# A graph kernel's message stage: two of eight tiles gathered by TensorE from one-hots, destination one-hots made on ScalarE

## Chip, cores and metric

One core of one Trainium2 chip runs the whole program. The metric is the time of one execution on the device in microseconds (us); of several executions the median counts.

## The reference

Four graph layers in a row work on 3125 nodes of 64 features and 103125 edges sorted by destination. The change touches only the last one, which computes for every edge a message, sums the messages by destination, and takes the mean:

```
edge_in = jnp.concatenate([edge_feat, hid[src]], axis=1)
msg = jax.nn.relu(edge_in @ W1 + b1)
msg_sum = jax.ops.segment_sum(msg, dst, num_segments=N_NODES)
cnt = jax.ops.segment_sum(jnp.ones((msg.shape[0],), dtype=msg.dtype), dst, num_segments=N_NODES)
reduced = msg_sum / jnp.maximum(cnt, 1.0)[:, None]
```

Since `edge_in @ W1` is `edge_feat @ W1[:64] + hid[src] @ W1[64:]`, the kernel forms the second product once for each node (a table of 3200 rows of 64, `g_t` in DRAM, with the bias added) and gathers its rows for the edges.

## The kernel before

The program is a row of stages with a barrier between them: tables, dense weights, the hops of layer 0, layer 1, attention over the edges, its node part, then `stage_messages` and `stage_output`. Only `stage_messages` matters here, at about 3200 to 4264 us of the span. The stage before it (`stage_nodes`) leaves the table both in SBUF (`gt`, 128 partitions x 25 chunks x 64 columns) and in DRAM (`g_t`).

The edges are cut into 403 tiles of 256 (`T1`), each tile into two halves of 128. Because the edges are sorted by destination, a tile meets few blocks of 64 destinations; the 451 pairs of a tile and a block (`V2`) are called visits. Each engine has its program written out, with semaphores between the engines.

- SyncE (L1587) loads a tile's edge features, transposed, 64 KB, into one of eight buffers.
- POOL (L1595) issues for each tile two indirect DMAs, one for each half, that fetch the 128 table rows of the half's sources into one of eight buffers. It may not start tile t before VectorE has added tile t - 8.
- PE, step i: the tile's product of edge features and W1 (L1609, two f32 matmuls, four instructions), then visit i - 2 (L1618, again two matmuls and four instructions): a one-hot of the destinations times the tile's messages, summed into PSUM. The slot of the visit's tile is worked out from packed words by PE's own register instructions (`own.slot`), with a load of new words every eight visits. Before tile i PE waits for the addition of tile i - 2.
- VectorE, step i: adds product and gathered rows (L1642), adds the sum of visit i - 3 to the block in SBUF (L1648), and makes the two halves of the one-hot of visit i + 1 (L1653).
- ScalarE (L1628): Relu of the sum, as the messages.

```python
wait(po, added, t - R + 1)
for s in range(2):
    po.indirect_dma_start(G[t % R][:, s, :], None, g_t..., bass.IndirectOffsetOnAxis(ap=m.src2[:, s, t:t + 1], axis=0))
```

After the last tile 48 visits are left over (the loop on PE runs to V2 + 2), then the output stage divides by the counts and multiplies with the second weight.

Of the kernel before, what the change touches and what calls it, by code (L numbers as in the profile page):

```python
# [20 lines left out]
NCH = 25  # L21
# [6 lines left out]
TE = 256  # L28
T1 = -(-EDGES // TE)
# [26 lines left out]
BD = 64  # L56
J2 = NDST // BD
JN = 2 * NCH
JPAD = 64
V2 = T1 + J2 - 1  # L60
# [4 lines left out]
R = 8  # L65
RT = 64
# [103 lines left out]
def stage_tables(nc, m, last0, last, dst, src, w):  # L170
# [4 lines left out]
    with ExitStack() as ctx:  # L175
        sem = lambda n: ctx.enter_context(nc.semaphore(n))
# [27 lines left out]
        wmax, wall = take(1), take(1)  # L204
        wexp = take(1).bitcast(I32)
# [4 lines left out]
        s_pool = sem("tab_pool"); s_src = sem("tab_src"); s_wmax = sem("tab_wmax"); s_wall = sem("tab_wall")  # L210
# [21 lines left out]
        @block.gpsimd  # L232
        def _(po):
            po.iota(iotaI, pattern=[[1, V0P]], base=0, channel_multiplier=0).then_inc(s_iota, 1)
            for s in schemes:
                po.iota(s["tI"], pattern=[[P, s["C"]]], base=0, channel_multiplier=1).then_inc(s_iota, 1)
            po.memset(m.ident[:, :], 0.0).then_inc(s_pool, 1)
            po.wait_ge(s_pool, 1)
            po.affine_select(out=m.ident[:, :], in_=m.ident[:, :], compare_op=ALU.not_equal, fill=1.0, base=0,
                             pattern=[[-1, P]], channel_multiplier=1).then_inc(s_iota, 1)  # L240

            po.wait_ge(s_tcs, 1)
            for a, arr in enumerate((tiles(dst, TB), tiles(src, TB), tiles(w, TB))):
# [9 lines left out]
            po.partition_all_reduce(wall, wmax, P, bass.bass_isa.ReduceOp.max).then_inc(s_wall, 1)  # L253

        @block.tensor
        def _(pe):
# [32 lines left out]
        def _(dve):  # L289
            chain = m.dve_step.on(dve)  # L290
# [5 lines left out]
            for s in schemes:  # L296
# [4 lines left out]
                for c in range(s["C"]):  # L301
                    ins = dve.tensor_scalar(s["cmp"][:, c, :], iotaF[:, 0:s["VP"]], s["end"][:, c:c + 1], None, ALU.is_gt)
# [62 lines left out]
            chain(dve.tensor_copy(m.tab(ROW), rowT[:, 0:VT]))  # L365


            dve.wait_ge(s_wall, 1)
# [746 lines left out]
def wait(eng, sem, n):  # L1115

    if not isinstance(n, int) or n > 0:
        eng.wait_ge(sem, n)
# [438 lines left out]
def stage_messages(nc, m, keep, w1, efT, g_t):  # L1557

    with ExitStack() as ctx:
        sem = lambda n: ctx.enter_context(nc.semaphore(n))  # L1560
        take = Take(m.big)
        halves = lambda a: a.rearrange("p (s c) -> p s c", s=2)
        acc = keep["acc3"]
        take.at = keep["end"]
        w_e = take(D, D)
        G = [halves(take(2 * D)) for _ in range(R)]
        ef = [take(TE, D) for _ in range(R)]
        M = take(RT * 2 * MW).rearrange("p (t s c) -> p t s c", t=RT, s=2)
        oh = [halves(take(2 * BD)) for _ in range(4)]
        T = [halves(take(2 * D)) for _ in range(4)]  # L1570
        psM = [halves(m.PB[0][:, 0:2 * D]), halves(m.PB[1][:, 0:2 * D])]
# [5 lines left out]
        oh_ready = sem("ms_oh")  # L1577
        summed = sem("ms_A")
        acc_ready = sem("ms_acc")
        block = ctx.enter_context(nc.Block())  # L1580
# [9 lines left out]
        def _(po):  # L1590
            po.wait_ge(init, 1)
            for t in range(T1):
                wait(po, added, t - R + 1)
                for s in range(2):
                    po.indirect_dma_start(G[t % R][:, s, :], None, g_t.rearrange("a p c -> (a p) c"), bass.IndirectOffsetOnAxis(  # L1595
                        ap=m.src2[:, s, t:t + 1], axis=0)).then_inc(m.landed_g[t % R], 16)

        @block.tensor
        def _(pe):
            pe.wait_ge(init, 1)  # L1600
            pe.wait_ge(s_in, 16)
            own = Blocks(nc, m, mybir.EngineType.PE)
            for i in range(V2 + 2):
                t = i
                if t < T1:
                    pe.wait_ge(m.landed_e[t % R], before(t) + landed(t))
                    wait(pe, added, t - 1)
                    for s in range(2):
                        ins = pe.matmul(psM[t % 2][:, s, :], ef[t % R][:, s * P:(s + 1) * P], w_e, start=(s == 0), stop=(s == 1))  # L1609
# [12 lines left out]
        @block.scalar  # L1622
        def _(act):
            act.wait_ge(init, 1)
            for t in range(T1):
                act.wait_ge(added, t + 1)
                wait(act, summed, t - RT + J2)
                nc.scalar.activation(M[:, t % RT, :, 0:D], T[t % 4], ACT.Relu).then_inc(m_ready, 1)  # L1628

        @block.vector  # L1630
        def _(dve):
            dve.memset(M[:, :, :, D:], 1.0)
            dve.memset(acc, 0.0).then_inc(init, 1)
            dve.wait_ge(init, 1)
            own = Blocks(nc, m, mybir.EngineType.DVE)
            for i in range(-1, V2 + 3):
                t = i
                if 0 <= t < T1:
                    dve.wait_ge(m_done, t + 1)
                    dve.wait_ge(m.landed_g[t % R], 2 * before(t) + landed(t, 2))  # L1640
                    wait(dve, m_ready, t - 3)
                    dve.tensor_tensor(T[t % 4], psM[t % 2], G[t % R], ALU.add).then_inc(added, 1)  # L1642
# [6 lines left out]
                v = i + 1  # L1649
                if v < V2:  # L1650
                    wait(dve, summed, v - 3)
                    for s in range(2):
                        ins = dve.tensor_scalar(oh[v % 4][:, s, :], m.iotaH[:, 0:BD], m.rel2[:, s, v:v + 1], None, ALU.is_equal)  # L1653
                    ins.then_inc(oh_ready, 1)


def stage_output(nc, m, keep, w2, b2, out):
# [64 lines left out]
def build(nc, last0, last, x, src, dst, w, ea, efT, L0_gnn_W, L0_gnn_b, L1_gnn_W1, L1_gnn_b1, L1_gnn_W2, L1_gnn_b2, L1_gnn_W3,  # L1722
# [4 lines left out]
    with ExitStack() as ctx:  # L1727
# [19 lines left out]
        stage_messages(nc, m, keep, L3_gnn_W1[0:D, :], efT, g_t)  # L1747
        stage_output(nc, m, keep, L3_gnn_W2, L3_gnn_b2, out)


# [35 lines left out]
```

## Time and profile before

| | us |
|---|---|
| median of 3 runs | 4325.3 (4322.21 to 4327.46) |
| the profiled execution | 4315.32 |
| its span, first to last instruction | 4313.5 |
| message stage, first gather to last | 3204.8 to 4209.8 |
| visits without a tile | 4212 to 4264 |

In the rows below a time is in us unless it is called ns. A group of instructions gives line, engine, operation, what it writes and reads with the shape, and the count; then its busy time in us, the mean of one in ns, and the idle time of the engine just before it with what ended most of that. "issue" is time in which an engine waited for nothing that the profile shows. PE is TensorE's matmul, PEld its weight load, DVE VectorE, ACT ScalarE, POOL GpSimd, SP SyncE. PEclk is the share of TensorE's full clock that was granted.

### The profile page before, as it was taken

The numbers are of one execution on the slowest core, as the hardware profiler recorded it, in microseconds if no ns is written. First come the engines' busy times: TensorE is split into PE (matmuls) and PEld (weight loads), VectorE is DVE, ScalarE is ACT, GpSimd is POOL, SyncE is SP. The second block draws the span as 40 slices with busy tenths as digits, with TensorE's granted clock in tenths as the row PEclk, the third lists the DMA queues.
The fourth block names the chain that finished last, engine by engine and source line by source line (L and its number), as shares of the span: only waits on it lengthen the run. The fifth ranks groups of instructions, "written<-read, shape, count | busy, mean of one in ns | idle before, by whom it ended". The sixth has DMA issues, their size and how long they took to land. (4 is left out here: it accounts for less than half of the span.)

```text
span 4313.5 us, 77204 instructions
## 1 busy us (share of the span) xinstructions
PE 3220.9 (75%) x17068; PEld 2196.1 (51%) x17069; DVE 1953.8 (45%) x6431; ACT 1183.6 (27%) x2939; POOL 1602.6 (37%) x1778
## 2 busy tenths in 40 slices
PE   1676666777999799966888787878666666666667
PEld 1344344444555333324666666666555555555555
DVE  4555555545666200025555555556533333333333
ACT  0455555540000000003444444444311111111110
POOL 3000000000000000005777777774027777777770
PEclk6787878779999899987888889899755555555555
DMA  0111111112333577733333233232012222222210
GB/s 28 44 47 47 47 49 49 47 48 61 100 91 115 199 290 273 274 108 85 67 67 68 67 67 68 67 68 54 16 27 54 53 54 54 53 54 53 54 50 11
DMA packets 418788, 337.62 MB, mean 78 GB/s; under 512 B 175992, under 2 KB 392088, under 8 KB 418488
## 3 DMA queue, kind: packets, MB, share of 16 engines
q1 hardware_dynamic: 362536, 277.79, 20.6%
q0 software_dynamic: 52736, 55.42, 5.5%
q8 instruction: 139, 2.28, 0.2%
q14 instruction: 161, 1.32, 0.1%
q10 hardware_dynamic: 3216, 0.82, 0.1%
HBM read 287.96 MB, written 45.86 MB: 77 GB/s over the span
## 5 line engine op out<-in xcount | busy, mean ns | idle before, releaser
L1595 POOL DMA_INDIRECT big<-message_table,src x806 | 760.6, 944 | 474.4 <-issue 244.5
L1332 POOL DMA_INDIRECT big<-row_table,src x806 | 761.5, 945 | 307.5 <-issue 226.5
L1609 PE MATMUL banks<-big 64*128 64x64 f32 x1612 | 437.1, 424 | 290.6 <-DVE big L1642 279.2
L481 PE MATMUL banks<-work 128*128 128x226 f16 x1197 | 383.5, 320 | 256.3 <-DVE work L449 229.1
L1609 PEld LDWEIGHTS banks<-big 64*128 64x128 f32 x1612 | 372.6, 319 | 353.0 <-issue 336.6
L994 PE MATMUL banks<-big,work 128*64 128x512 f32 (+1 forms) x1050 | 402.2, 543 | 27.9 <-DMA big<-weights_dense 27.9
L1357 PE MATMUL banks<-big 97*128 x902 | 352.2, 476 | 86.1 <-issue 82.2
L833 PE MATMUL banks<-big,work 128*128 128x512 f16 (+1 forms) x1750 | 347.8, 356 | 33.4 <-DVE work L932 17.4
L1628 ACT ACTIVATE big<-big 128x128 f32<-128x128 f32 x403 | 125.2, 311 | 895.9 <-DVE big L1642 892.1
L1642 DVE TENSOR_TENSOR big<-banks,big 128x128 f32<-128x128 f32 x403 | 117.4, 291 | 550.0 <-PE banks L1609 315.9
L1422 DVE TENSOR_REDUCE big<-banks 128x1 f32<-128x256 f32 x451 | 190.8, 423 | 383.6 <-PE banks L1357 379.2
L482 PE MATMUL banks<-work 128*128 128x200 f16 x1197 | 363.9, 304 | 0.0
L483 PE MATMUL banks<-work 128*128 128x200 f16 x1197 | 357.0, 298 | 0.0
L1618 PE MATMUL banks<-big 128*64 x1804 | 312.6, 328 | 55.7 <-issue 43.2
L481 PEld LDWEIGHTS banks<-work 128*128 128x128 f16 x1197 | 130.6, 109 | 434.8 <-issue 408.5
L1177 POOL MEMSET big<- 32x6400 f32 x1 | 5.4, 5426 | 913.5 <-POOLq L946 913.5
L426 POOL COPY work<-work 128x100 f16<-128x100 f16 x120 | 35.6, 298 | 788.5 <-DVE work L449 771.4
L512 ACT ACTIVATE work<-banks,scales 128x800 f32<-128x800 f32 x196 | 181.5, 926 | 422.8 <-PE banks L483 416.8
L1373 PE MATMUL banks<-big 128*128 x1804 | 293.3, 290 | 0.0
L1618 PEld LDWEIGHTS banks<-big 128*64 128x64 f32 x1804 | 228.0, 216 | 115.4 <-issue 74.2
L994 PEld LDWEIGHTS banks<-big,work 128*64 128x64 f32 x1050 | 131.6, 138 | 283.8 <-issue 282.7
L444 DVE TENSOR_TENSOR work<-iotaH,work 128x1280 f16<-128x1280 f16 x120 | 99.0, 825 | 387.4 <-PE banks L483 387.3
(281 smaller groups left out, 5161.9 us busy)
## 6 DMA issues: line engine op xcount, KB each, us to landing
big<-weights_dense SPq DMA_DIRECT2D x18, 6400.0 KB, 20.2
weights_dense<-work SPq DMA_DIRECT2D x196, 200.0 KB, 1.9
work<-weights_dense SPq DMA_DIRECT2D x196, 200.0 KB, 2.6
big<-q_table SPq DMA_DIRECT2D x451, 64.0 KB
big<-in_efT SPq DMA_DIRECT2D x403, 64.0 KB
big<-in_ea SPq DMA_DIRECT2D x403, 32.0 KB
big<-row_table,src POOLq DMA_INDIRECT x806
big<-message_table,src POOLq DMA_INDIRECT x806
```

The lines of the kernel that those rows point to most:

```text
L481: pe.matmul(to(CW, CW + CAW), rows[:, 0, t, :], cols[:, t, :], start=False, stop=True, skip_group_check=True)
L482: pe.matmul(to(0, CW), rows[:, 1, t, :], cols[:, t, 0:CW], start=False, stop=True, skip_group_check=True)
L483: pe.matmul(to(0, CW), rows[:, 2, t, :], cols[:, t, 0:CW], start=False, stop=True, skip_group_check=True).then_inc(vis_done, 1)
L833: ins = pe.matmul(m.PB[c % 4][:, 0:width(c)], z[k][:, a, :, :], counts[:, a, c * DC:c * DC + width(c)], start=(a == 0), stop=(a == NCH - 1))
L994: ins = pe.matmul(out, lhsT(a), st[buffer(c)][:, 0:n // BW, a * BW:(a + 1) * BW], start=(a == 0), stop=False)
L1332: po.indirect_dma_start(rows[:, t % RT, s, 0:D], None, x_t.rearrange("a p c -> (a p) c"), bass.IndirectOffsetOnAxis(ap=m.src2[:, s, t:t + ...
L1357: pe.matmul(psS[v % 2], qT[v % R][0:XW, :], XF[0:XW, bass.ds(slot, 1), :].rearrange("p t e -> p (t e)"), start=False, stop=True).then_inc( ...
L1373: ins = pe.matmul(psA[v % 2], PT[v % 2][:, s * P:(s + 1) * P], rows[:, bass.ds(slot, 1), s, :].rearrange("p t c -> p (t c)"), start=(s == ...
L1422: dve.tensor_reduce(rm[s3], psS[i % 2], op=ALU.max, axis=X, negate=True).then_inc(s_small, 1)
L1595: po.indirect_dma_start(G[t % R][:, s, :], None, g_t.rearrange("a p c -> (a p) c"), bass.IndirectOffsetOnAxis(ap=m.src2[:, s, t:t + 1], ax ...
L1609: ins = pe.matmul(psM[t % 2][:, s, :], ef[t % R][:, s * P:(s + 1) * P], w_e, start=(s == 0), stop=(s == 1))
L1618: ins = pe.matmul(psA[v % 4], oh[v % 4][:, s, :], M[:, bass.ds(slot, 1), s, :].rearrange("p t c -> p (t c)"), start=(s == 0), stop=(s == 1))
```

## The change

Tiles 6 and 7 of every eight, from tile 14 on and up to tile 399, are no longer gathered by POOL. For such a pair of tiles (512 edges, a chain), SyncE loads their source numbers onto all 128 partitions (256 KB), ScalarE turns them into f16 keys relative to the partition, and VectorE makes for each of the table's 25 chunks of 128 nodes a one-hot of 128 x 512 f16. PE multiplies it with that chunk of the table, kept in SBUF in two f16 parts (high and low, 128 columns together, as the weights; the one-hot's 512 columns move), and sums over the chunks in a bank of PSUM. ScalarE copies the sum, 128 x 512, to SBUF as f16 (`hT`), and PE adds both parts to the tile's product by one more matmul for each half, with an identity twice above itself (`comb`). ScalarE then takes the Relu straight from PSUM with a scale that undoes the table's scaling. The table is split once, by VectorE in step 3, after a maximum over all partitions by POOL. The 25 chunk matmuls of a chain are spread over eight steps, three or four in each, from three steps before the chain's group of eight; the one-hots are made two steps ahead of that, into 32 buffers.

The destination one-hots move from VectorE to ScalarE: |rel - iota| for each half (Abs), then 1 - that (Relu).

One semaphore of the first stage is merged with another. The core of the diff of `stage_messages`:

```diff
+GP = 8
+HOT = 32
+def on_pe(t):
+    return t >= GP and t % GP >= GP - 2 and t - t % GP + GP <= T1
+def pool_tiles(t):
+    return sum(not on_pe(u) for u in range(t))
+def chains():
+    return [t for t in range(0, T1, GP) if on_pe(t + GP - 2)]
+def chunks_of_step(i):
+    return [(q, a) for q, t in enumerate(chains()) for u in range(GP) if i == t - 3 + u for a in range(u * NCH // GP, (u + 1) * NCH // GP)]
...
+        hot = [take(TE).bitcast(F16) for _ in range(HOT)]
+        keyI = [take(2 * TE).bitcast(I32) for _ in range(2)]
+        hT = [take(TE).bitcast(F16) for _ in range(2)]
+        psH = [m.PB[6], m.PB[7]]
...
         @block.sync
+                if t % GP == 0 and on_pe(t + 2 * GP - 2):
+                    q = chains().index(t + GP)
+                    wait(sp, key_ready, q - 1)
+                    edges = src[(t + 2 * GP - 2) * TE:(t + 2 * GP) * TE]
+                    sp.dma_start(keyI[q % 2], edges.partition_broadcast(P)).then_inc(m.landed_q[q % 2], 16)
...
         @block.gpsimd
+                if on_pe(t):
+                    continue
+                wait(po, added, n - R + 1)
...
+                if n == 2:
+                    po.wait_ge(s_max, 1)
+                    po.partition_all_reduce(gall, gmax, P, bass.bass_isa.ReduceOp.max).then_inc(s_max, 1)
...
         @block.tensor
+                        if on_pe(t):
+                            q = chains().index(t - t % GP)
+                            pe.wait_ge(h_copied, q + 1)
+                            e = (t % GP - (GP - 2)) * TE + s * P
+                            pe.matmul(psM[t % 2][:, s, :], ef[t % R][:, s * P:(s + 1) * P], w_s, start=(s == 0), stop=False)
+                            ins = pe.matmul(psM[t % 2][:, s, :], hT[q % 2][:, e:e + P], comb, start=False, stop=(s == 1))
...
+                for q, a in chunks_of_step(i):
+                    n = q * NCH + a
+                    if a == 0:
+                        pe.wait_ge(s_max, 3)
+                        wait(pe, h_copied, q - 1)
+                    pe.wait_ge(hot_ready, n + 1)
+                    pe.matmul(psH[q % 2], table[:, a, :, :].rearrange("p s d -> p (s d)"), hot[n % HOT],
+                              start=(a == 0), stop=(a == NCH - 1)).then_inc(hot_used, 1)
...
         @block.scalar
+                if t % GP == 2 and on_pe(t + GP + 4):
+                    nc.scalar.activation(key[q % 2], keyI[q % 2], ACT.Identity, bias=down).then_inc(key_ready, 1)
+                if on_pe(t + 1) and t % GP == GP - 3:
+                    act.wait_ge(hot_used, NCH * (q + 1))
+                    nc.scalar.copy(hT[q % 2], psH[q % 2]).then_inc(h_copied, 1)
...
+                    if on_pe(t):
+                        ins = nc.scalar.activation(M[:, t % RT, :, 0:D], psM[t % 2], ACT.Relu, scale=m.unscale)
...
+                    for s in range(2):
+                        ins = nc.scalar.activation(away[v % 2][:, s, :], m.iotaH[:, 0:BD], ACT.Abs, bias=m.rel2[:, s, v:v + 1], scale=-1.0)
...
+                    nc.scalar.activation(oh[v % 4], away[v % 2], ACT.Relu, bias=1.0, scale=-1.0).then_inc(oh_ready, 1)
...
         @block.vector
+                for q, a in chunks_of_step(i + 2):
+                    wait(dve, hot_used, n - HOT + 1)
+                    dve.tensor_scalar(hot[n % HOT], key[q % 2], float(P * a - CENTER), None, ALU.is_equal).then_inc(hot_ready, 1)
-                        ins = dve.tensor_scalar(oh[v % 4][:, s, :], m.iotaH[:, 0:BD], m.rel2[:, s, v:v + 1], None, ALU.is_equal)
```

## Rows read from the trace of the kernel before

**Rows 1.** The page, part 2: TensorE's granted clock in 40 slices

```profile
PEclk6787878779999899987888889899755555555555
```

**Rows 2.** Message stage, 3210 to 4205 us, grouped by shape

```profile
L1595 POOL DMA_INDIRECT big<-message_table,src x798 | 753.0, 944 | 243.2 <-issue 242.3 <-DVE big L1642 0.9
L1609 PE MATMUL banks<-big 64*128 64x64 f32 x1593 | 432.3, 424 | 275.9 <-DVE big L1642 275.1
...
L1618 PE MATMUL banks<-big 128*64 x1596 | 276.7, 328 | 36.8 <-issue 35.2 <-ACT big L1628 0.8 <-DVE big L1653 0.8
...
L1653 DVE TENSOR_SCALAR big<-iotaH,rel 128x64 f32<-128x64 f16 x796 | 198.8, 313 | 0.9 <-issue 0.5 <-PE banks L1618 0.2
L1628 ACT ACTIVATE big<-big 128x128 f32<-128x128 f32 x398 | 123.7, 311 | 870.0 <-DVE big L1642 866.2 <-PE banks L1618 3.8
L1642 DVE TENSOR_TENSOR big<-banks,big 128x128 f32<-128x128 f32 x399 | 116.3, 291 | 541.7 <-PE banks L1609 314.4 <-issue 207.5 <-DMA big<-message_table,src 19.5
L1648 DVE TENSOR_TENSOR big<-big,banks 64x65 f32 x396 | 85.1, 215 | 83.6 <-issue 60.3 <-PE banks L1618 2.3
```

**Rows 3.** One line alone: POOL's gather in the message stage

```profile
L1595 POOL DMA_INDIRECT big<-message_table,src x806: 940/944/1021, 3204.8 to 4209.8; - x162
...
  issue: 244.5, 802
```

**Rows 4.** Stretches: length, busy PE PEld DVE ACT POOL, clock, DMA share, GB/s

```profile
1233.80:1237.20 3.40, 3.40 (x9) 1.21 (x8) 1.90 (x3) 0.00 (x0) 0.00 (x0) 0.51 0.69 194
1240.00:1243.00 3.00, 3.00 (x20) 1.92 (x20) 1.79 (x6) 0.58 (x1) 0.00 (x0) 1.00 0.00 0
2000.00:2970.00 970.00, 778.84 (x4664) 631.79 (x4664) 538.32 (x2722) 465.29 (x1556) 733.14 (x778) 0.89 0.30 67
...
3125.00:3150.00 25.00, 19.39 (x83) 15.87 (x83) 6.42 (x9) 6.61 (x10) 0.00 (x0) 0.50 0.00 0
3210.00:4210.00 1000.00, 684.95 (x3205) 572.53 (x3204) 371.24 (x1598) 124.30 (x400) 755.85 (x802) 0.50 0.20 53
```

**Rows 5.** Timeline of one tile: start, us, engine, line, operation

```profile
3703.38 1.09 PE L1609 MATMUL banks<-big 64*128 64x64 f32 x4 [0.82 <-DVE big L1642]
...
3704.39 0.69 PE L1618 MATMUL banks<-big 128*64 x4
```

**Rows 6.** Timeline, hops of layer 0, columns as in rows 5

```profile
1234.31 0.15 PEld L833 LDWEIGHTS banks<-big,work 128*128 128x128 f16 x1 [0.28 <-issue]
...
1236.45 0.15 PEld L833 LDWEIGHTS banks<-big,work 128*128 128x128 f16 x1 [0.28 <-issue]
...
1241.07 2.10 PE L833 MATMUL banks<-big,work 128*128 128x512 f16 x9
```

**Rows 7.** One line alone: POOL's gather in the edge stage

```profile
L1332 POOL DMA_INDIRECT big<-row_table,src x806: 940/944/1215, 1968.9 to 2974.9; - x162
...
  PE banks L1346: 14.0, 46
  PE banks L1373: 4.9, 16
```

**Rows 8.** Last visits, 4212 to 4264 us, grouped by shape

```profile
L1618 PE MATMUL banks<-big 128*64 x199 | 34.4, 327 | 16.9 <-issue 7.3 <-DVE big L1653 6.5 <-ACT big L1628 1.5
...
L1653 DVE TENSOR_SCALAR big<-iotaH,rel 128x64 f32<-128x64 f16 x96 | 19.4, 240 | 0.1
```

**Rows 9.** Nearest operations, whole span, grouped by shape

```profile
L1403 DVE COPY big<-iotaH 128x64 f16<-128x64 f16 x2 | 0.2, 160 | 0.0
...
L302 DVE TENSOR_SCALAR big<-big 128x512 bf16<-128x512 f32 x4 | 1.7, 483 | 0.0
...
L1394 ACT ACTIVATE big<-big 128x1 f32<-128x1 f32 x451 | 91.5, 203 | 270.6 <-DVE big L1433 243.6 <-issue 14.4 <-PE banks L1365 12.4
...
L859 ACT COPY work<-banks 128x512 f32<-128x512 f32 x60 | 35.1, 585 | 380.1 <-PE banks L833 380.1
...
L707 POOL PARTITION_ALL_REDUCE colsN<-colsN x1 | 2.3, 2306 | 63.5 <-DVE colsN L736 63.5
```

More of the change, by code:

```diff
@@ L1564, in stage_messages @@
         take.at = keep["end"]
+        gt = take(NCH * D)
         w_e = take(D, D)
+        w_s = take(D, D)
         G = [halves(take(2 * D)) for _ in range(R)]
@@ L1569, in stage_messages @@
         oh = [halves(take(2 * BD)) for _ in range(4)]
+        away = [halves(take(2 * BD)) for _ in range(2)]
         T = [halves(take(2 * D)) for _ in range(4)]
+        table = take(NCH * D).bitcast(F16).rearrange("p (a s d) -> p a s d", a=NCH, s=2)
+        comb = take(D // 2).bitcast(F16)
+        hot = [take(TE).bitcast(F16) for _ in range(HOT)]
+        keyI = [take(2 * TE).bitcast(I32) for _ in range(2)]
+        key = [take(TE).bitcast(F16) for _ in range(2)]
+        hT = [take(TE).bitcast(F16) for _ in range(2)]
+        down, downI = take(1), take(1).bitcast(I32)
+        gmax, gall = take(1), take(1)
+        wexp = take(1).bitcast(I32)
         psM = [halves(m.PB[0][:, 0:2 * D]), halves(m.PB[1][:, 0:2 * D])]
         psA = [m.PB[2 + i][0:BD, 0:MW] for i in range(4)]
+        psH = [m.PB[6], m.PB[7]]
         init = sem("ms_init"); s_in = sem("ms_in")
@@ L1577, in stage_messages @@
         oh_ready = sem("ms_oh")
+        away_ready = sem("ms_away")
         summed = sem("ms_A")
         acc_ready = sem("ms_acc")
+        key_ready = sem("ms_key")
+        hot_ready = sem("ms_hot")
+        hot_used = sem("ms_hot_used")
+        h_copied = sem("ms_h")
+        s_max = sem("ms_max"); s_down = sem("ms_down")
         block = ctx.enter_context(nc.Block())
@@ L1606, in _ @@
                     pe.wait_ge(m.landed_e[t % R], before(t) + landed(t))
[L1607 to L1610 removed]
+                    if t >= 2:
+                        if on_pe(t - 2):
+                            pe.wait_ge(m_ready, t - 1)
+                        else:
+                            pe.wait_ge(added, pool_tiles(t - 1))
+                    for s in range(2):
+                        if on_pe(t):
[4 more added lines that the diff above has]
+                            ins = pe.matmul(psM[t % 2][:, s, :], hT[q % 2][:, e:e + P], comb, start=False, stop=(s == 1))
+                        else:
+                            ins = pe.matmul(psM[t % 2][:, s, :], ef[t % R][:, s * P:(s + 1) * P], w_e, start=(s == 0), stop=(s == 1))
+                    ins.then_inc(m_done, 1)
+                for q, a in chunks_of_step(i):
[6 more added lines that the diff above has]
+                              start=(a == 0), stop=(a == NCH - 1)).then_inc(hot_used, 1)
                 v = i - 2
@@ L1624, in _ @@
             act.wait_ge(init, 1)
[L1625 to L1628, printed above, removed]
+            act.wait_ge(s_down, 2)
+            for i in range(-2, V2):
+                t = i
+                if t % GP == 2 and on_pe(t + GP + 4):
+                    q = chains().index(t + 6)
+                    act.wait_ge(m.landed_q[q % 2], -(-(V2 - q % 2) // R) * 16 + 16 * (q // 2 + 1))
+                    wait(act, hot_ready, NCH * (q - 1))
+                    nc.scalar.activation(key[q % 2], keyI[q % 2], ACT.Identity, bias=down).then_inc(key_ready, 1)
+                if on_pe(t + 1) and t % GP == GP - 3:
+                    q = chains().index(t - t % GP)
+                    act.wait_ge(hot_used, NCH * (q + 1))
+                    wait(act, m_done, t - 2 * GP + 3)
+                    nc.scalar.copy(hT[q % 2], psH[q % 2]).then_inc(h_copied, 1)
+                if 0 <= t < T1:
+                    wait(act, summed, t - RT + J2)
+                    if on_pe(t):
+                        act.wait_ge(m_done, t + 1)
+                        act.wait_ge(s_max, 3)
+                        ins = nc.scalar.activation(M[:, t % RT, :, 0:D], psM[t % 2], ACT.Relu, scale=m.unscale)
+                    else:
+                        act.wait_ge(added, pool_tiles(t + 1))
+                        ins = nc.scalar.activation(M[:, t % RT, :, 0:D], T[pool_tiles(t) % 4], ACT.Relu)
+                    ins.then_inc(m_ready, 1)
+                v = i + 1
+                if 0 <= v < V2:
+                    wait(act, oh_ready, v - 1)
+                    for s in range(2):
+                        ins = nc.scalar.activation(away[v % 2][:, s, :], m.iotaH[:, 0:BD], ACT.Abs, bias=m.rel2[:, s, v:v + 1], scale=-1.0)
+                    ins.then_inc(away_ready, 1)
+                v = i
+                if 0 <= v < V2:
+                    act.wait_ge(away_ready, v + 1)
+                    wait(act, summed, v - 3)
+                    nc.scalar.activation(oh[v % 4], away[v % 2], ACT.Relu, bias=1.0, scale=-1.0).then_inc(oh_ready, 1)
@@ L1634, in _, with split @@
             dve.wait_ge(init, 1)
             own = Blocks(nc, m, mybir.EngineType.DVE)
+            def split():
+                dve.wait_ge(s_max, 2)
+                dve.wait_ge(s_in, 16)
+                chain(dve.tensor_scalar(wexp, gall.bitcast(I32), 0x7F800000, None, ALU.bitwise_and))
+                chain(dve.tensor_scalar(wexp, wexp, float(87 << 23), None, ALU.max))
+                chain(dve.tensor_scalar(m.scale.bitcast(I32), wexp, -1.0, float(268 << 23), ALU.mult, ALU.add))
+                chain(dve.tensor_scalar(m.unscale.bitcast(I32), wexp, -float(14 << 23), None, ALU.add))
+                dve.tensor_scalar(w_s, w_e, m.scale[0:D, :], None, ALU.mult)
+                chain(dve.tensor_scalar(gt, gt, m.scale, None, ALU.mult))
+                wide = gt.rearrange("p (a d) -> p a d", a=NCH)
+                chain(dve.tensor_copy(table[:, :, 0, :], wide))
+                dve.tensor_tensor(table[:, :, 1, :], wide, table[:, :, 0, :], ALU.subtract).then_inc(s_max, 1)
@@ L1636, in _ @@
             for i in range(-1, V2 + 3):
+                if i == 3:
+                    split()
                 t = i
-                if 0 <= t < T1:
+                if 0 <= t < T1 and not on_pe(t):
+                    n = pool_tiles(t)
                     dve.wait_ge(m_done, t + 1)
-                    dve.wait_ge(m.landed_g[t % R], 2 * before(t) + landed(t, 2))
-                    wait(dve, m_ready, t - 3)
-                    dve.tensor_tensor(T[t % 4], psM[t % 2], G[t % R], ALU.add).then_inc(added, 1)
+                    dve.wait_ge(m.landed_g[n % R], 2 * before(n) + landed(n, 2))
+                    if n >= 4:
+                        dve.wait_ge(m_ready, [u for u in range(t) if not on_pe(u)][-4] + 1)
+                    dve.tensor_tensor(T[n % 4], psM[t % 2], G[n % R], ALU.add).then_inc(added, 1)
```

33 lines of the change are left out of this document (20 added, 13 removed).

## The prediction

> **What bounds the kernel now.** I read the page first; its strip of the granted clock shows the low level from about 3080 us to the end, while the stage of edges before that alternates between the levels [rows 1]. The change touches one stage, so the next view was that stage alone, grouped by shape [rows 2]: two gathers of POOL for each tile, 0.944 us each, and POOL idle for nothing but "issue". The view of the gather's line says it in counts: 802 of 806 gathers waited only for POOL's own issuing [rows 3]. From first to last they take 1005.0 us, so one costs 1005.0 / 805 = 1.248 us, a tile 2.497 us, eight tiles 19.97 us. The others wait for that: VectorE's addition and PE's message matmul sit idle in every tile [rows 2]. So POOL's issuing bounds the stage, and a gather that is not issued is worth 1.248 us, until another engine is slower.
>
> **What the change removes.** Tiles 6 and 7 of every eight, from 14 to 399, leave POOL: 49 groups, 98 tiles, 196 gathers. POOL then needs 12 x 1.248 = 14.98 us for a group where it needed 19.97. If nothing else were slower: 49 x 4.99 = 244.5 us. The sum has to ask what the others need for a group.
>
> **PE.** In this stage PE runs at 0.50 of its clock, 1.2 GHz, throughout [rows 4]. At that level a group costs:
> - message matmuls, kept, four instructions a tile: 1.09 us for four, the last alone 0.424 [rows 2, 5], so (1.09 - 0.424) / 3 = 0.222 us each, 32 of them 7.10 us;
> - sums into the blocks, kept: (0.69 - 0.328) / 3 = 0.121 us each [rows 2, 5], 32 of them 3.87 us;
> - new, 25 chunk matmuls, weights 128x128 f16, 512 columns. The hops of layer 0 have this very shape: at the low level (0.51 [rows 4]) their weight loads start 2.14 us apart over five, 0.428 us each, the load of 0.15 us lying beside the stream; at the high level (1.00 [rows 4]) nine take 2.10 us [rows 6], 0.233 us each. So 10.70 us low, 5.83 us high;
> - new, four matmuls of 64 columns: 64 / 512 x 0.428 = 0.053 us each, 0.21 us (0.6 if their loads of 0.15 us show).
> Sum at the low level **21.9 us**, more than the 19.97 of now. At the high level: 5.8 us for the chunks and, if the rest halves as they do, 5.6 us for it: **11.4 us**; if the rest does not halve, 17.0.
>
> So the clock decides, and rows must say which way. PE at 68% busy for 1000 us stayed at 0.50, and so did a dense stretch of 64-row matmuls, 78% busy; the edge stage, 80% busy with operands of 97 and 128 rows, had 0.89 on the mean [rows 4]. After the change PE at the low level would have no idle time at all (21.9 against 14.98), and half its work would be full 128x128 products with 512 columns, the shape that ran at 1.00 in the hops. I take it that the clock rises, and that it alternates as in the edge stage. That stage is the model in another way: POOL issues there at the same pace, (2974.9 - 1968.9) / 805 = 1.250 us, and all that PE's slow spells cost it was 14.0 + 4.9 = 18.9 us of waiting in 1006, 1.9% [rows 7], because POOL works up to eight tiles ahead. Hence POOL remains the bound, at 12 x 1.25 x 1.019 = **15.3 us a group**.
>
> PE's new waits: before a gathered tile for the copied rows (h_copied), made a step earlier; before a chunk for its one-hot, made two steps ahead. Queued behind either are the step's remaining chunks and a visit. In the last visits PE needs 52 / (199 / 4) = 1.05 us each for 0.69 us of matmuls, the rest being its own register work [rows 5, 8]; in the loop that lies beside the tile's and the chunks' matmuls. Cost nothing; without the cover 0.2 to 0.35 us a step, which at the high level still leaves PE at 11.4 + 2.8 = 14.2.
>
> **VectorE.** The destination one-hots go (two of 0.313 us a visit). The new one-hots are 128x512, f16 from f16, with a constant. Below: a 64-column f16 copy, 0.160 us. Above: 512 columns of bf16 out of f32, 0.483 us [rows 9]. Beside POOL the old ones took 0.313 us, in the last visits without POOL 0.240 [rows 2, 8], so 0.073 comes on top: 0.23 to 0.56 us. I take the middle, 0.39, since the width speaks for the upper row and the 16-bit input for the lower: 25 x 0.39 + 6 x 0.291 + 8 x 0.215 = 13.2 us a group, under POOL's 15.3. At the upper bound 17.4, and VectorE would be the bound (a rival).
>
> **ScalarE.** Per step a Relu (0.311 us), two |rel - iota| of 64 columns and one 1 - |.| of 128; per group a key and a copy of 512 columns. One column took 0.203 us, 128 took 0.311 [rows 2, 9]: 0.26 for 64, 0.64 for 512; a 512-column copy out of PSUM 0.585 [rows 9]. 8 x (0.311 + 0.52 + 0.311) + 1.2 = 10.4 us a group; at most 11.2 with 0.311 for the small ones. Hidden behind POOL, the one-hots being two steps early. In the 48 last visits 0.83 us stands against PE's 1.05: nothing, up to 10 us if ScalarE's waits add 0.4 us.
>
> **The rest.** POOL gets one all-reduce after the second tile, in front of every later gather: 2.3 us by the one in layer 0 [rows 9], +2.3. VectorE then splits the table, two 1600-column passes of up to 1600 / 512 x 0.483 = 1.5 us and some 2 us more: 5 us, while POOL runs ahead over free buffers: nothing (without that cover, +5). SP issues 49 key loads of 256 KB in front of later edge loads; they wait for a key made two groups earlier, and DMA is busy 0.20 of its time [rows 4]: nothing. The renamed semaphore of the first stage: nothing.
>
> **Sum.** 4315.3 (the profiled execution's own time, 1.8 over its span) - 49 x (19.97 - 15.3) + 2.3 = 4315.3 - 228.8 + 2.3 = 4088.8, say **4089 us**. The runs' median of 4325.3 lies 10 us above that execution; this offset goes to the range.
>
> **A rule against it.** The old one-hots' 0.073 us shows that VectorE and POOL keep each other out somewhere; there VectorE waits, and the gather is at 0.944 us in both POOL stages [rows 2, 7]. The Trainium skill, SBUF — State Buffer, section "Who interferes with whom", says that a one-input VectorE operation in a two-port mode and a GpSimd one exclude each other, and that whichever starts first keeps the other out altogether. By that rule the gathers could be what waits: rival 3.
>
> **Rivals.**
> 1. **The clock stays low: slower.** PE is the bound at 21.9 us a group, 49 x 1.93 + 2.3 = 97 us more, 4412 us. It decides once PE is low for over (19.97 - 11.4) / (21.9 - 11.4) = 0.82 of the stage. For: 64-row matmuls at 78% busy stayed low, and 7.1 of the 21.9 us are such. Against: the edge stage and the hops. The Trainium skill, TensorE: Matmul & The Clock Gate, "The HAM clock gate", says that throttled is the default and activity releases it; the edge stage agrees, the 64-row stretch does not. 0.12.
> 2. **VectorE becomes the bound** at the upper bound of its one-hots, 17.4 us: 4315.3 - 126 + 2.3 = 4192 us. For: 13.2 is near 15.3, and register work for the blocks comes on top. 0.13.
> 3. **The one-hots hold off POOL.** 0 to 25 x 0.32 = 8 us a group on the gathers; from 0.20 us per one-hot (4.99 / 25) the kernel is slower, at the full price 4315.3 + 49 x 3.0 + 2.3 = 4465 us. Against: VectorE is the one that waits now. 0.04.
> 4. **PE partly slow**: a mixed clock, or message matmuls that do not halve, 17.0 us: 4315.3 - 145.5 + 2.3 = 4172 us. 0.12.
>
> **How the numbers follow.** The forecast has 0.59. About 0.2%, 9 us, is what a measurement of this kernel can tell from no change. Faster by more: forecast, 2 and 4, 0.84. Slower: 1 and most of 3, 0.15. Within: 0.01. The range goes from POOL alone without slow spells, 4315.3 - 49 x 4.99 + 2.3 = 4073, to rival 2's 4192; left out are rivals 1 and 3.
>
> **What would show it.** Right: 610 gathers at 1.25 us, nearly all waiting for "issue", a stage clock of 0.8 or more, chunk matmuls about 0.22 us apart for most of the time, groups of 15 to 15.5 us. Wrong by rival 1: clock 0.50, POOL idle to a full buffer (VectorE's addition); by 2: VectorE without idle time, one-hots near 0.5 us; by 3: gathers over 1.25 us. Last visits that grow from 52 us would show ScalarE's one-hots as late.

## The result, and the profile after

The changed kernel takes 4610.7 us (median of 8 runs), the kernel before 4320.7 us beside it on the same chip (8 runs): a ratio of 1.067, 95% interval 1.065 to 1.069. It is slower by 290 us; the forecast was 4089 us, faster. The direction is rival 1's, whose 4412 us was still 199 us too low.

The page's strips of the profile after, TensorE's busy tenths and the granted clock in 40 slices of 115 us:

```profile
PE   1666676679997999667877777875999999999997
...
PEclk6877878789998999888888999885555555555555
```

The last 12 slices are the message stage and, in the last of them, the output. TensorE is at 9 or more in the first 11 of these, and the clock is at the low level, 1.2 GHz, from end to end, as before [rows 1]. One stretch in numbers (from and to, length, busy time and count of PE, PEld, DVE, ACT and POOL, granted clock, DMA share, GB/s):

```profile
3300.00:4480.00 1180.00, 1180.00 (x4261) 656.91 (x4259) 368.00 (x1783) 420.56 (x1555) 539.75 (x549) 0.50 0.18 46
```

The gather's line alone, its first and last start, and what POOL waited for ahead of it (us, times):

```profile
L1648 POOL DMA_INDIRECT big<-message_table,src x610: 940/947/2156, 3208.5 to 4479.6; - x153
...
  DVE big L1773: 561.6, 279
  issue: 101.6, 331
```

610 gathers in place of 806 [rows 3], but they are spread over 1271.1 us where the 806 took 1005.0: 266 us of the loss. The rest is at the ends: the first gather starts 3.7 us later, and from the last gather to the end there are 124.8 us in place of 103.7, as the tiles still in the buffers are worked off at the new pace. 266.1 + 3.7 + 21.1 = 290.9 us, all of the difference between the two spans. POOL's main wait is no longer for its own issuing: it stands for 562 us until VectorE's addition frees a buffer, and VectorE in turn waits for the tile's matmuls. The stage grouped by shape, 3300 to 4480 us (last column: idle time before, and for whom):

```profile
L1685 PE MATMUL banks<-big 128*128 128x512 f16 x1144 | 555.3, 626 | 0.0
L1648 POOL DMA_INDIRECT big<-message_table,src x549 | 540.3, 984 | 640.4 <-DVE big L1773 555.7 <-issue 84.8
L1677 PE MATMUL banks<-big 64*128 64x64 f32 x1098 | 306.2, 431 | 0.0
L1779 DVE TENSOR_SCALAR big<-big 128x512 f16<-128x512 f16 x1143 | 260.0, 283 | 0.0
L1694 PE MATMUL banks<-big 128*64 x1467 | 255.5, 329 | 0.0
...
L1728 ACT ACTIVATE big<-iotaH,rel 128x64 f32<-128x64 f16 x732 | 209.1, 333 | 0.0
...
L1734 ACT ACTIVATE big<-big 128x128 f32<-128x128 f32 x366 | 107.6, 294 | 0.0
...
L1773 DVE TENSOR_TENSOR big<-banks,big 128x128 f32<-128x128 f32 x274 | 79.7, 291 | 630.6 <-PE banks L1677 630.6
```

None of TensorE's lines has idle time before it; POOL and VectorE wait for hundreds of microseconds. A step of TensorE in the timeline (start, us, engine, line; ends are modelled, so distances are read from start to start), first one with a TensorE tile, then a plain one:

```profile
3803.01 0.69 PE L1674 MATMUL banks<-big 64*128 64x64 f32 x2
3803.63 0.23 PE L1675 MATMUL banks<-big 128*128 128x64 f16 x1
3803.79 0.69 PE L1674 MATMUL banks<-big 64*128 64x64 f32 x2
3804.41 0.24 PE L1675 MATMUL banks<-big 128*128 128x64 f16 x1
3804.46 1.47 PE L1685 MATMUL banks<-big 128*128 128x512 f16 x3
3805.86 0.70 PE L1694 MATMUL banks<-big 128*64 x4
3806.48 1.11 PE L1677 MATMUL banks<-big 64*128 64x64 f32 x4
...
3812.62 1.11 PE L1677 MATMUL banks<-big 64*128 64x64 f32 x4
3813.66 1.46 PE L1685 MATMUL banks<-big 128*128 128x512 f16 x3
3815.06 0.70 PE L1694 MATMUL banks<-big 128*64 x4
3815.68 1.11 PE L1677 MATMUL banks<-big 64*128 64x64 f32 x4
```

A plain step is 3.06 us, one with a TensorE tile 3.47 us, and the one step of eight that has four chunks is 0.43 us longer. So eight tiles cost 6 x 3.06 + 2 x 3.47 + 0.43 = 25.7 us (25.77 between the gathers of one group and of the next) against 19.97 before: 49 x 5.8 = 284 us.

The plain step also shows what the forecast's low-clock sum of 21.9 lacked. At the prices of the prediction its three parts are 4 x 0.222 = 0.89, 3 x 0.428 = 1.28 and 4 x 0.121 = 0.48 us; from start to start they take 1.04, 1.40 and 0.62. At each change from one kind of matmul to another 0.12 to 0.15 us go by that the idle column does not show. That is 0.41 us a step and 3.3 us for eight steps; the alternating halves of the two TensorE tiles add 0.6.

### The profile page after: what moved, and what is told of

Same layout as the page of the kernel before. It is cut to its first block and busy times, and to the rows that moved or that the text cites. A ratio compares the mean times of both kernels' runs of the same rounds, so it can differ in the third digit from the quotient of the medians.

```text
span 4604.4 us, 82136 instructions
## 1 busy us (share of the span) xinstructions
PE 3808.9 (83%) x18489; PEld 2332.8 (51%) x18490; DVE 1975.6 (43%) x6668; ACT 1559.6 (34%) x4390; POOL 1442.3 (31%) x1584
## 5 line engine op out<-in xcount | busy, mean ns | idle before, releaser
L1648 POOL DMA_INDIRECT big<-message_table,src x610 | 602.4, 988 | 663.2 <-DVE big L1773 561.6
L1685 PE MATMUL banks<-big 128*128 128x512 f16 x1225 | 594.6, 626 | 0.0
L1773 DVE TENSOR_TENSOR big<-banks,big 128x128 f32<-128x128 f32 x305 | 88.8, 291 | 697.1 <-PE banks L1677 674.8
L1677 PE MATMUL banks<-big 64*128 64x64 f32 x1220 | 339.6, 431 | 26.1 <-DVE big L1773 15.5
L1677 PEld LDWEIGHTS banks<-big 64*128 64x128 f32 x1220 | 282.8, 321 | 63.5 <-issue 16.2
L1722 ACT ACTIVATE big<-big 128x128 f32<-128x128 f32 x305 | 94.8, 311 | 583.8 <-DVE big L1773 583.7
L1779 DVE TENSOR_SCALAR big<-big 128x512 f16<-128x512 f16 x1225 | 280.2, 284 | 0.0
```

Source lines behind the costliest of these rows:

```text
L1648: po.indirect_dma_start(G[n % R][:, s, :], None, g_t.rearrange("a p c -> (a p) c"), bass.IndirectOffsetOnAxis(ap=m.src2[:, s, t:t + 1], ax ...
L1685: pe.matmul(psH[q % 2], table[:, a, :, :].rearrange("p s d -> p (s d)"), hot[n % HOT], start=(a == 0), stop=(a == NCH - 1)).then_inc(hot_u ...
```

## The experiments

Theory A: TensorE at 1.2 GHz ends every step, and its gaps belong to its time. Theory B: the clock stays low because the order of the matmuls keeps breaking the rows of chunks; the work itself would let it rise. The rivals are the other engines: C (VectorE), D (ScalarE), E (POOL held off by one-hots).

| run | median us | ratio to before, 95% interval |
|---|---|---|
| the changed kernel | 4610.7 | 1.067 [1.065, 1.069] |
| e1, chunks in every second step | 4137.6 | 0.956 [0.953, 0.960] |
| e2, all tiles on POOL | 4333.0 | 1.003 [1.001, 1.004] |
| e3, destination one-hots on VectorE | 4612.8 | 1.068 [1.066, 1.070] |
| e4, seven bursts | 4203.7 | 0.972 [0.969, 0.975] |
| e5, order inside the TensorE tile | 4580.9 | 1.061 [1.059, 1.063] |
| e6, e1 with spread one-hots | 4132.9 | 0.956 [0.953, 0.959] |
| e7, narrow chunks | 4429.7 | 1.025 [1.023, 1.027] |
| e8, e6 with destination one-hots on VectorE | 4144.8 | 0.960 [0.958, 0.962] |
| e9, e6 and e5 together | 4120.8 | 0.955 [0.953, 0.957] |
| e10, e6 with one-hots placed apart | 4155.6 | 0.962 [0.960, 0.964] |
| e11, one burst | 4464.2 | 1.034 [1.032, 1.036] |

**Who ends the step: e2, e3, e7.** e2 takes the TensorE tiles away:

```diff
-    return t >= GP and t % GP >= GP - 2 and t - t % GP + GP <= T1
+    return False
```

> All tiles are gathered by GpSimd again; only the destination one-hots on ScalarE and the table's split remain of the change. Theory A (the loss is TensorE's): the time of the kernel before, 4321 plus at most 10 us for the split and the all-reduce. Theory D (ScalarE's three-instruction one-hots come late and hold the step up): at least a third of the 290 us stays, 4420 us or more.

Measured: 4333.0 us, 12 us above the kernel before and 2 more than theory A allowed; the 806 gathers are at 0.947 us and eight tiles at 19.97 again. In the profile the first gather starts at 3212.9 us, 8 later than before, and from first to last gather there are 1013.8 us in place of 1005.0. Nearly all of these 9 us lie in the first eight tiles, 29.0 us in place of 20.0, where the all-reduce stands between two gathers:

```profile
3216.86 0.94 POOL L1648 DMA_INDIRECT big<-message_table,src  x1 [0.30 <-issue]
3223.97 0.38 POOL L1653 PARTITION_ALL_REDUCE big<-big  x1 [6.17 <-issue]
3224.54 1.19 POOL L1648 DMA_INDIRECT big<-message_table,src  x1 [0.19 <-issue]
```

Between these two gathers 6.74 us pass in place of 0.30. Two later gathers, while VectorE splits the table, take 1.81 and 2.16 us. D falls: ScalarE's one-hots cost next to nothing.

e3 is the other half, the destination one-hots moved back to VectorE, the rest as changed:

```diff
-                        ins = nc.scalar.activation(away[v % 2][:, s, :], m.iotaH[:, 0:BD], ACT.Abs, bias=m.rel2[:, s, v:v + 1], scale=-1.0)
...
+                        ins = dve.tensor_scalar(oh[v % 4][:, s, :], m.iotaH[:, 0:BD], m.rel2[:, s, v:v + 1], None, ALU.is_equal)
```

> As the changed kernel, but the destination one-hots back on VectorE. Theory A (TensorE is the bound): 4611 within 10 us, as neither VectorE nor ScalarE ends a step. Theory D (ScalarE's one-hots are late): clearly lower, 4330 to 4550. Theory C (VectorE is the crowded engine): higher, by some 8 x 0.3 us for eight tiles, 49 x 2.4 = 120 us, about 4730.

Measured: 4612.8 us, groups of 25.77 us. Neither engine's one-hots matter at this pace: C and D fall.

e7 leaves every wait and one-hot in place and makes only TensorE's stream shorter; for 12 of the 25 chunks it leaves out three quarters of the pair's edges:

```diff
+                    w = P if a % 2 else 4 * P
-                    pe.matmul(psH[q % 2], table[:, a, :, :].rearrange("p s d -> p (s d)"), hot[n % HOT],
+                    pe.matmul(psH[q % 2][:, 0:w], table[:, a, :, :].rearrange("p s d -> p (s d)"), hot[n % HOT][:, 0:w],
```

> The changed kernel with 12 of the 25 chunk matmuls over 128 columns in place of 512: three quarters of the selected rows' sums of these chunks are left out; all one-hots, waits and counts stay. Theory A (TensorE at 1.2 GHz ends the steps): 12 x 384 columns / 1.2 GHz = 3.84 us less for eight tiles, 21.9 us, 49 x 3.84 = 188 us, 4423 us with the clock at 0.50. Rival (VectorE's, ScalarE's or GpSimd's work ends the steps): 4590 to 4611 us.

Measured: 4429.7 us with groups of 21.94 us, 3.83 less for the 3.84 expected. Columns at 1.2 GHz are the price, one for one: A stands.

**The gaps: e5.**

```diff
+                        for s in range(2):
+                            pe.matmul(psM[t % 2][:, s, :], ef[t % R][:, s * P:(s + 1) * P], w_s, start=(s == 0), stop=False)
+                        for s in range(2):
+                            ins = pe.matmul(psM[t % 2][:, s, :], hT[q % 2][:, e + s * P:e + (s + 1) * P], comb, start=False, stop=(s == 1))
                     for s in range(2):
...
-                            pe.matmul(psM[t % 2][:, s, :], ef[t % R][:, s * P:(s + 1) * P], w_s, start=(s == 0), stop=False)
-                            ins = pe.matmul(psM[t % 2][:, s, :], hT[q % 2][:, e:e + P], comb, start=False, stop=(s == 1))
```

> Only the order of the four matmuls of a TensorE tile is changed: both halves' edge features first, then both halves' gathered parts. Theory A (the gaps at each change of kind are TensorE time): two changes fewer in each of two tiles of eight, 4 x 0.135 us x 49 = 26 us, 4585 us at an unchanged clock of 0.50. Theory B: the same, and if the steps with TensorE tiles are then unbroken enough, the clock rises in some groups of eight tiles, each of which takes 10 us less; so 4585 or lower. A rival that has the loss elsewhere (waits on other engines' results): 4611, no change.

Measured: 4580.9 us, eight tiles in 25.18 us, 0.59 less for 0.54 expected. The same eight matmuls of a TensorE tile in e5's timeline, now two rows in place of four:

```profile
3815.03 1.12 PE L1674 MATMUL banks<-big 64*128 64x64 f32 x4
3816.08 0.29 PE L1676 MATMUL banks<-big 128*128 128x64 f16 x2
3816.18 1.47 PE L1687 MATMUL banks<-big 128*128 128x512 f16 x3
```

The chunks behind them start 1.15 us after the tile began; in the changed kernel it is 1.45 (3803.01 to 3804.46). So the gaps are TensorE's time, two changes 0.30 us; the clock stayed at 0.50 here too.

**The clock: e1, e4, e11.** e1 issues the same matmuls in another order:

```diff
-    return [(q, a) for q, t in enumerate(chains()) for u in range(GP) if i == t - 3 + u for a in range(u * NCH // GP, (u + 1) * NCH // GP)]
+    return [(q, a) for q, t in enumerate(chains()) for u in range(1, GP, 2) if i == t - 3 + u for a in range((u - 1) * NCH // GP, (u + 1) * NCH // GP)]
```

> The same 25 chunk matmuls for eight tiles, but 6 or 7 of them in every second step and none in the steps between. Theory A (TensorE at 1.2 GHz is the bound, and of its 25.8 us for eight tiles some 3.9 are gaps of about 0.135 us at each change from one kind of matmul to another): with the clock still at 0.50, four changes for eight tiles fall away, 4 x 0.135 x 49 = 26 us, so about 4585 us. Theory B (A, and the clock stays low only because the steps never hold a long enough unbroken row of chunks): the granted clock of the message stage rises above 0.8, and the stage becomes GpSimd's, about 4090 to 4200 us. Theory C (VectorE's source one-hots hold the stage up, by coming late or by holding off GpSimd): no change or slower, 4610 to 4640, as VectorE must now make them in bursts.

Measured: 4137.6 us, 473 us below the changed kernel, with not one matmul fewer. e4 adds work:

```diff
+                    for _ in range(20 if a == 0 and q % 8 == 0 else 0):
+                        pe.matmul(psH[q % 2], table[:, a, :, :].rearrange("p s d -> p (s d)"), hot[n % HOT], start=True, stop=True)
                     pe.matmul(psH[q % 2], table[:, a, :, :].rearrange("p s d -> p (s d)"), hot[n % HOT],
```

> TensorE is given more work: ahead of the first chunk of every eighth chain (7 of 49) the chunk's matmul runs 20 times more, into the bank that the chain starts anew anyway; the output is the same. Theory A alone (the clock stays at 0.50 whatever is done in this stage): 7 x 20 x 0.428 = 60 us more, 4671 us. Theory B (the clock is low because the row of chunks is too often broken, and once up it holds, as a step then has the same work in half the time): the granted clock goes to 1.00 after the first burst, and the time falls in spite of the added work, to 4090 to 4250 us. Between the two (it rises at each burst and falls back after it): 4560 to 4660 us.

Measured: 4203.7 us, so 140 matmuls more and 407 us less. From gather to gather, groups take either 15.2 to 16.2 us or 25.6 to 25.8; one is between, at 17.3, and the first, sixteen gathers and the all-reduce, takes 29.3. The clock goes up with the first burst, as theory B said, but does not hold. Four stretches, columns as above:

```profile
3234.60:3255.00 20.40, 18.54 (x115) 10.74 (x112) 9.42 (x43) 9.04 (x35) 15.52 (x17) 1.00 0.27 66
3256.00:3435.00 179.00, 179.00 (x644) 99.22 (x643) 57.44 (x275) 64.10 (x238) 95.73 (x98) 0.50 0.21 50
3436.00:3725.50 289.50, 288.44 (x1826) 172.22 (x1824) 157.08 (x736) 171.65 (x643) 215.85 (x214) 1.00 0.32 78
3727.00:3855.00 128.00, 128.00 (x459) 70.68 (x458) 40.56 (x194) 45.93 (x170) 71.50 (x74) 0.50 0.21 50
```

Each low stretch ends with the next burst (3432 and 3852 us). Each begins where TensorE waits for ScalarE's copy of the gathered rows:

```profile
3254.26 0.40 PE L1674 MATMUL banks<-big 64*128 64x64 f32 x2 [1.86 <-ACT big L1715]
...
3725.62 0.40 PE L1674 MATMUL banks<-big 64*128 64x64 f32 x2 [0.87 <-ACT big L1715]
```

e11 has the burst at `q == 8` alone:

> The changed kernel with one burst only, 20 more matmuls ahead of the ninth chain. Theory B (the same instructions have two paces, 25.8 us for eight tiles at 0.50 and about 15.8 at 1.00, and each holds itself): the groups from the burst on take 15.8 us without further bursts, until some stall drops the clock, after 10 to 40 of them: 10 us less for each, 4210 to 4520 us. Rival (each burst lifts the clock only while it lasts or for a group or two): 4590 to 4620 us.

Measured: 4464.2 us, 147 below the changed kernel. e11 by stretches, and TensorE's timeline around the rise and around the fall:

```profile
3430.00:3448.00 18.00, 18.00 (x59) 8.97 (x58) 5.74 (x29) 6.12 (x22) 9.69 (x10) 0.50 0.18 42
3448.00:3656.00 208.00, 206.22 (x1317) 124.10 (x1315) 114.50 (x538) 125.88 (x472) 153.82 (x153) 1.00 0.32 79
3657.00:4330.00 673.00, 673.00 (x2430) 374.58 (x2429) 211.92 (x1026) 241.22 (x892) 320.90 (x327) 0.50 0.19 47
```

```profile
3441.30 1.12 PE L1677 MATMUL banks<-big 64*128 64x64 f32 x4
3442.35 7.26 PE L1686 MATMUL banks<-big 128*128 128x512 f16 x20
3449.44 0.81 PE L1687 MATMUL banks<-big 128*128 128x512 f16 x3
3450.19 0.45 PE L1696 MATMUL banks<-big 128*64 x4
...
3454.60 0.66 PE L1677 MATMUL banks<-big 64*128 64x64 f32 x4
3455.18 0.82 PE L1687 MATMUL banks<-big 128*128 128x512 f16 x3
3455.94 0.45 PE L1696 MATMUL banks<-big 128*64 x4
3456.31 0.66 PE L1677 MATMUL banks<-big 64*128 64x64 f32 x4
...
3653.62 0.82 PE L1687 MATMUL banks<-big 128*128 128x512 f16 x3
3654.37 0.45 PE L1696 MATMUL banks<-big 128*64 x4
3656.24 0.66 PE L1674 MATMUL banks<-big 64*128 64x64 f32 x2 [1.42 <-ACT big L1715]
```

The 20 matmuls run from 3442.35 us; the clock is at 0.50 up to 3448 and at 1.00 from there, for 208 us: 14 groups of eight tiles at 15.4 to 15.9 us without another burst. The step is the changed kernel's own, three chunks and a tile and a visit, now 1.71 us long (3454.60 to 3456.31) in place of 3.06. Then TensorE waits 1.42 us for ScalarE's copy (L1715), the clock is back at 0.50, and it stays there for the remaining 673 us. So the same instructions have two paces, and either can last: B stands, but for the fall after 20 us in e4. e1 makes the rows of chunks longer and the changes of kind fewer at once. e5 takes changes away and leaves the rows, and the clock stays low; the bursts add a row and leave the changes, and it rises.

All three falls of e4 and e11 inside the stage come right behind a wait for the copy. That this wait dropped the clock was not tried by itself, and not every one did: one of 0.59 us in e11 (at 3640.24) and one of 1.79 us in e1 (at 3541.19, in a stretch of 42 us at 1.00) brought no fall.

The Trainium skill, TensorE: Matmul & The Clock Gate, section "The HAM clock gate", says that the throttled state is the default and that activity releases it. The burst agrees with that; the changed kernel shows that a TensorE without idle time in the records can stay throttled for 1180 us.

**What is left above the forecast: e6, e8, e9, e10.** With the clock up the rest of e1 is POOL's: of its 610 gathers 564 wait for "issue" alone. In e1's timeline one gather beside a row of six one-hots:

```profile
3573.05 1.94 POOL L1648 DMA_INDIRECT big<-message_table,src  x1 [0.30 <-issue]
```

```profile
3573.57 1.29 DVE L1779 TENSOR_SCALAR big<-big 128x512 f16<-128x512 f16 x6
```

The next gather, with no one-hot beside it, took 0.95. But a like row of six 2.8 us earlier left the two gathers beside it at 0.94 and 1.02. e6 lets VectorE make three or four one-hots a step, as in the changed kernel, while TensorE still takes them in bunches, one step earlier:

```diff
+def bunch_of_step(i):
+    return [(q, a) for q, t in enumerate(chains()) for u in range(0, GP, 2) if i == t - 3 + u for a in range(u * NCH // GP, (u + 2) * NCH // GP)]
...
-                for q, a in chunks_of_step(i):
+                for q, a in bunch_of_step(i):
```

> TensorE takes 6 or 7 chunks in every second step, as in the run with pairs but one step earlier, while VectorE makes the one-hots 3 or 4 a step as in the changed kernel. In the run with pairs one gather in each eight tiles lasted 1.8 to 2.0 us in place of 0.94, and TensorE's tiles waited for the copied part. Theory E (a gather is held off by an unbroken row of VectorE's one-hots, and the late copy lets the clock fall): the long gathers shrink to 1.2 to 1.6 us, eight tiles take 15.4 to 15.8 us, the clock is above 0.9 in the stage, 4095 to 4125 us. Rival (the long gathers have another cause, as once in so many gathers): eight tiles stay at 16.1 us and the time at 4138 within 10 us.

Measured: 4132.9 us, the rival's value. There are more long gathers (62 over 1.2 us in place of 43), each of them shorter (mostly 1.2 to 1.7 us), and all together they cost nearly the same. From 3300 to 4030 us the clock was 0.95 on the mean, e1's 0.91. Here only TensorE's order differs from the changed kernel's, so the order alone brings the rise. e8 puts the destination one-hots on VectorE too:

> The schedule of the spread run with the destination one-hots back on VectorE. Theory E: VectorE has room for them (16 small one-hots of about 0.25 us in eight tiles), so the time is that of the spread run within 10 us. Rival (VectorE's added work delays its additions or lengthens more gathers): 30 to 100 us above the spread run.

Measured: 4144.8 us, 12 above e6, just outside theory E's band and far from the rival's. e9 is e6 with e5's order:

> The spread run with the four matmuls of a TensorE tile reordered (both halves' edge features first). Theory E (with the clock up, GpSimd's gathers alone set the pace, and TensorE's gaps no longer count): 4133 within 10 us. Rival (what is left above the forecast, 44 us, comes from the short falls of the clock, which fewer gaps would make rarer): 4090 to 4115 us.

Measured: 4120.8 us, between the two values, which leaves that question open. It is the lowest median, 4.5% below the kernel before and 10.6% below the changed one, but its five times (4119.6 to 4132.2) lie within e6's four (4119.1 to 4137.6). e10 breaks the rows of one-hots up (`make` issues the one-hots of the step that it is given, with their waits):

```diff
+                make(hots[0:1])
...
                     dve.tensor_tensor(T[n % 4], psM[t % 2], G[n % R], ALU.add).then_inc(added, 1)
...
+                make(hots[1:2])
...
                     dve.tensor_tensor(a, a, psA[v % 4], ALU.add).then_inc(acc_ready, 1)
+                make(hots[2:])
```

> The spread run with VectorE's three or four one-hots of a step placed apart: one ahead of the addition of the tile, one behind it, the rest behind the block sum. In the spread run gathers beside 1.25 us or more of one-hots last 1.37 to 1.74 us on the mean, those beside less 0.95 to 1.05, and all gathers together take 45 us more than at 0.944 each. Theory E (an unbroken row of one-hots holds a gather off): gathers of over 1.2 us fall from 62 to under 25, 4095 to 4120 us. Rival (the sum of the one-hots counts, not the row): 4133 within 10 us.

Measured: 4155.6 us, above e6 and above both expected values, with 125 gathers over 1.2 us where theory E expected under 25. The gathers' line of the pages of e1, e6 and e10, and of e2, which makes no source one-hots (busy, mean ns, idle before):

```profile
L1648 POOL DMA_INDIRECT big<-message_table,src x610 | 627.6, 1029 | 185.7 <-issue 171.6
```

```profile
L1653 POOL DMA_INDIRECT big<-message_table,src x610 | 620.9, 1018 | 185.7 <-issue 172.6
```

```profile
L1653 POOL DMA_INDIRECT big<-message_table,src x610 | 648.7, 1063 | 185.7 <-issue 171.0
```

```profile
L1648 POOL DMA_INDIRECT big<-message_table,src x806 | 763.0, 947 | 245.4 <-issue 240.5
```

Against 610 x 0.944 = 576 us the gathers cost 52, 45 and 73 us more. So the unbroken row is not what holds a gather off, and theory E falls in that form; more rows with fewer one-hots each gave more long gathers. That the source one-hots are behind it rests on the comparison with e2 and with the kernel before (0.944 to 0.947), and on the timelines: from 3300 to 4030 us no gather that has no one-hot beside it takes over 0.96 us in e1, e6 or e10. Which moment of a gather is the one that gets held off stays open.

The Trainium skill, SBUF — State Buffer, "Who interferes with whom", says of VectorE in a two-port mode and GpSimd that the one that issues first shuts the other out for its whole instruction. The gather of 1.94 us agrees with the direction. But 291 of e6's 379 gathers beside a one-hot in that stretch take 1.05 us or less, so a full exclusion of each pair is not what these runs show; nor does a row show the mode that VectorE ran in.

## Why the prediction was wrong

**The step that failed** is one sentence: "I take it that the clock rises, and that it alternates as in the edge stage." The bound on the other engines, the saved gathers and the range all hung on it. The clock stayed at 0.50 through the stage, and at 0.50 TensorE alone needs more for eight tiles than POOL did before. The reasons given for the rise were that TensorE would have no idle time and that half its work would be the hops' shape. The first came true and did not help. The second spoke for neither level, as the hops ran that shape at 0.51 too [rows 4], and it is true only of the sum: the hops run nine such matmuls in a row [rows 6], the changed kernel three between 1.7 us of tile and visit. e1 and e6 show that this order kept the clock from rising, since twice as many in a row and the same total bring 4138 and 4133 us; e11 shows that it can run at the high level for 208 us once something else has raised the clock. With e9's order the forecast's mechanism holds, POOL as the bound with the clock up for most of the stage, and its 4121 us stand 32 above 4089.

**The low-clock price was too small**, so that rival 1, which named the right state, gave 4412 us. It took 7.10 + 10.70 + 3.87 + 0.21 = 21.9 us for eight tiles; measured were 25.77. The chunk's price of 0.428 us was right (three in 1.40 us with the gap behind them). What was missing was the time at each change of kind, and rows of before had it: in [rows 5] four message matmuls and the visit behind them are 1.01 us apart, while four at 0.222 us make 0.89. With the measured 25.77 us in the sum, rival 1 comes to 49 x 5.8 + 2.3 = 286.5 us more, 4602 us against the measured 4610.7.

**The break-even** of 0.82 of the stage at the low level was too high for the same reason. At the high level eight tiles cost TensorE 6 x 1.71 + 2 x 2.02 + 0.22 = 14.5 us in e11 (3450.56 to 3452.58 is one step with a TensorE tile), not 11.4. 14.2, the value given for register work without cover, was near by luck: what was missing is the gaps again. At the halved prices the parts of a plain step make 0.44 + 0.70 + 0.24 = 1.38 us and it takes 1.71, so 0.33 us a step remain of the 0.41 at the low level. TensorE fits beside POOL's 14.98 with little to spare. With the fast groups' 15.8 us the change loses from (19.97 - 15.8) / (25.77 - 15.8) = 0.42 of the groups at the slow pace on. By their stretches at the low clock e11, with an estimated 36 of 49 groups slow, is slower than before, and e4, with 12 ((179 + 128) / 25.77), faster.

**Two smaller terms.** The all-reduce was put at 2.3 us by the one in layer 0. In e2 it held POOL for 6.4 us (6.74 less 0.30), and the first eight tiles took 9.0 us longer. TensorE's wait for the copied rows (h_copied) was put at nothing. At the low clock it is nothing, but with the clock up TensorE waited for it 18 times and 20.4 us in all in e1 (3300 to 4030 us), and every fall inside the stage in e4 and e11 stands behind it.

**What held.** POOL's 14.98 us for eight tiles, as a floor: groups of 15.2 and 15.3 us occur in e1, most are near 16. ScalarE's one-hots hidden: e2 and e3; the last visits did not grow either, as e2 has 104.5 us from the last gather to the end against 103.7 before. VectorE's one-hot was priced at 0.39 us and took 0.283 (0.227 by busy time, 260.0 / 1143, as neighbours overlap), so rival 2 never came near. The signs listed for rival 1, clock 0.50 and POOL idle to a full buffer behind VectorE's addition, are the ones that the profile has.

**Rival 3 was right in kind and small in size.** In the changed kernel the gathers are at 0.984 us on the mean, and it doesn't matter there. With the clock up (e1, e6, e10) they cost 45 to 73 us in the stage, 0.9 to 1.5 us for eight tiles. This takes the place of the 1.9% that the forecast allowed for the clock's slow spells, and with the rest of those e1 and e6 take mostly 15.7 to 16.2 us a group in place of 15.3.

## What to carry to other kernels

Price work that is added to TensorE at both levels of its clock, and ask whether the order in which it is issued will raise the clock; that the engine has no idle time in the profile does not answer it. Count a gap at each change of kind, from start to start, as it is in no busy or idle column. Where a stage can run at two paces, a short burst or a bunching of the longest matmuls costs one experiment and can show whether the other pace is there.

## What was not expected of the hardware

- TensorE without idle time in the records ran 1180 us at 1.2 GHz; a row of 20 matmuls of 512 columns then lifted the same instructions to 2.4 GHz for 208 us (e11), and in e4 once for only 20 us.
- Added work made the kernel faster: 140 matmuls more, 4611 to 4204 us (e4).
- 0.12 to 0.15 us pass at 1.2 GHz at each change between message matmuls, chunks and visits; taking two of three such changes out of a tile gained 0.30 us (e5).
- Spacing VectorE's one-hots apart made POOL's gathers longer, 1.063 us on the mean against 1.018 (e10 against e6).
